# Attention scores of two heads made in one step instead of two

### What is the reference?

```python
x = L0_attn_x                                   # (8, 512, 256)
xn = _layernorm(x)
# attention, 16 heads of 16, causal, with slopes * (j - i) added to the scores
kqv = xn @ W_kqv + b_kqv
k, q, v = jnp.split(kqv, 3, axis=-1)
attn = jnp.einsum('bqhd,bkhd->bhqk', q, k) / sqrt(16)
attn = softmax(attn + where(j > i, NEG_INF, slopes * (j - i)))
y = jnp.einsum('bhqk,bkhd->bqhd', attn, v).reshape(b, s, e) @ W_proj + b_proj
# mixture: 8 experts, each takes its best 512 of 4096 tokens; a token goes to one expert
moe = sum over e of gate_e * (gelu(xn @ W1[e]) @ W2[e])
return x + y + moe
```

### What does the change do?

For rows 0 to 5 the even slot makes the products of both halves, alternating between them, into the two score banks; the odd slot makes none. The first product waits for the exponentials of both slots before, and one signal after the last product, counting two, releases both exponentials. The rest of the list (maxima, values, transposes, projections) keeps its places; rows 6 and 7 are as before. `MASKED` is 6, so the masked branch of the new function has no use here.

```diff
@@ -1467,6 +1467,36 @@
                         c0 += w
                 last.then_inc(s_made, 1)
 
+            def both_scores(n, g, k):
+                v = NSJ * (NG * n + g) + k
+                p, (_, cs, ts) = n % 2, PARTS[k]
+                if g == 0 and k == 0:
+                    pe.wait_ge(c_in[p], 64 * (n // 2 + 1))
+                if v < V_LAST + 2:
+                    after(pe, exp_made, v)
+                elif v >= V_LAST + len(LAST_BANKS):
+                    pe.wait_ge(exp_made, v - len(LAST_BANKS) + 2)
+                masked = n >= MASKED
+                if masked:
+                    apart_ = {0: 1, 1: 6, 2: 4}[ts[0]]
+                    n_b = len(ts) * len(cs)
+                    for h in range(2):
+                        for e in range(2):
+                            blocks = score_bank(v + e).rearrange("p (a n) -> p a n", n=HALF)
+                            pe.matmul(blocks[:, h:h + apart_ * (n_b - 1) + 1:apart_, :], late64[own_half(e), h, :],
+                                      id64[own_half(e), None, :].broadcast_to([HALF, n_b, HALF]),
+                                      start=(h == 0), stop=False, skip_group_check=True)
+                c0 = 0
+                for i in cs:
+                    for t in ts:
+                        w = S - t * P
+                        for e in range(2):
+                            rows = own_half(e)
+                            last = pe.matmul(score_bank(v + e)[:, c0:c0 + w], ks[rows, p, 2 * g + i, t * P:(t + 1) * P],
+                                             qs[rows, p, 2 * g + i, t * P:S], start=not masked, stop=True, skip_group_check=True)
+                        c0 += w
+                last.then_inc(s_made, 2)
+
             def with_v(G, blocks):
                 n, g = G // NG, G % NG
                 for t in blocks:
@@ -1641,7 +1671,10 @@
                         if (n, g, k) == (SPLIT - 1, 1, 0):
                             pe.wait_ge(pos_made, 2)
                             code = [experts_of(j) for j in range(-(-WORK // SLOTS))]
-                        scores(n, g, k)
+                        if n >= SPLIT:
+                            scores(n, g, k)
+                        elif k % 2 == 0:
+                            both_scores(n, g, k)
                         if n < B - 1 and u == TURN:
                             after(pe, xadd_made, TB * n - 2)
                             after(pe, tot_read, len([a for a in TOTAL_AT if a < (n, g, k)]))
```

### Where does the old version spend its time?

One profiled execution on the slowest core, in us unless ns is written; L12 is line 12 of the kernel. 1 busy time (PEld: TensorE's weight loads), 2 busy tenths in 40 slices (PEclk: granted clock), 3 DMA queues, 4 the chain that ended last, 5 costly groups with the idle time before them and its releaser, 6 DMA issues.

```text
span 563.3 us, 13118 instructions
## 1 busy us (share of the span) xinstructions
PE 482.9 (86%) x4823; PEld 282.3 (50%) x4823; DVE 418.8 (74%) x861; ACT 344.4 (61%) x648; POOL 268.5 (48%) x471
## 2 busy tenths in 40 slices
PE   1989997667787797798788897999999999889897
PEld 1446653223233343343244343447999999644454
DVE  4988748999979889779988767674665665787442
ACT  4546663137567577476457766665666666776873
POOL 3796652436636448447446988750200000067750
PEclk9999999557879999898799998999999999999999
DMA  8899987734424244234225548854644442447651
GB/s 265 278 233 244 299 287 228 287 116 147 124 71 142 75 148 143 74 114 137 84 60 178 179 155 267 314 154 95 160 132 115 104 103 62 137 154 217 216 169 38
DMA packets 97959, 91.62 MB, mean 163 GB/s; under 512 B 30856, under 2 KB 88968, under 8 KB 97888
## 3 DMA queue, kind: packets, MB, share of 16 engines
q1 hardware_dynamic: 88856, 72.56, 43.3%
q0 software_dynamic: 5152, 14.53, 8.7%
q10 hardware_dynamic: 3888, 3.70, 2.1%
HBM read 43.92 MB, written 40.50 MB: 150 GB/s over the span
## 4 chain that ended last, share of the span: by engine, by line
PE 60%; DVE 21%; ACT 7%; DMA 4%; issue 4%; POOL 3%; SPq 0%; DVEq 0%; POOLq 0%; ACTq 0%
PE ps L1485 11%; PE ps L1596 9%; DVE mx L1066 9%; PE ps L1351 9%; PE ps L1465 6%; PE ps L1586 6%; PE ps L1513 4%; ACT pr_all L963 4%; PE ps L1587 3%; DVE mx L1061 3%; PE ps L1388 2%; PE ps L1382 2%; PE ps L1495 2%; PE ps L1460 1%; ACT ysb L899 1%
## 5 line engine op out<-in xcount | busy, mean ns | idle before, releaser
L963 ACT ACTIVATE pr_all<-ps 128x512 f32<-128x512 f32 x320 | 179.3, 597 | 89.8 <-PE ps L1465 87.5
L1066 DVE TENSOR_REDUCE mx<-ps 128x2 f32<-128x768 f32 (+1 forms) x192 | 157.6, 863 | 19.1 <-PE ps L1388 17.7
L1465 PE MATMUL ps<-qs,ks 64*128 64x512 f16 (+3 forms) x512 | 106.5, 313 | 18.6 <-ACT pr_all L963 15.2
L775 POOL TENSOR_SCALAR_AFFINE_SELECT pr_all<-pr_all 128x256 f32<-128x256 f32 (+1 forms) x168 | 70.2, 445 | 92.3 <-ACT pr_all L963 91.8
L1485 PE MATMUL ps<-pr_all,vt 128*17 128x512 f32 (+1 forms) x992 | 82.2, 451 | 0.2 <-DVE yqp L1115 0.2
L1388 PE MATMUL ps<-ks,qs 64*128 64x384 f16 (+3 forms) x512 | 77.0, 331 | 0.0
L1382 PE MATMUL ps<-step,pick 64*128 64x128 bf16 (+1 forms) x640 | 55.0, 223 | 24.2 <-DVE mx L1066 18.5
L1465 PEld LDWEIGHTS ps<-qs,ks 64*128 64x128 f16 x512 | 35.8, 97 | 59.3 <-ACT pr_all L963 42.0
L814 POOL DMA_INDIRECT w_low<-sorted_results,pos x16 | 15.4, 962 | 98.1 <-SPq L567 91.2
L1382 PEld LDWEIGHTS ps<-step,pick 64*128 64x128 bf16 x640 | 28.1, 98 | 67.3 <-DVE mx L1066 34.7
L1596 PE MATMUL ps<-vt,pr_all 128*128 x312 | 57.5, 273 | 0.8 <-DVE pr_all L1266 0.7
(11 more groups left out here) (222 smaller groups left out, 911.1 us busy)
## 6 DMA issues: line engine op xcount, KB each, us to landing
qs<-q_parts SPq DMA_DIRECT2D x64, 100.0 KB
ks<-k_parts SPq DMA_DIRECT2D x64, 96.0 KB
sorted_rows<-ecmp POOLq DMA_DIRECT2D x10, 512.0 KB, 6.6
sorted_results<-pr_all SPq DMA_DIRECT2D x39, 128.0 KB, 2.0
k_parts<-pr_all SPq DMA_DIRECT2D x16, 256.0 KB, 2.8
q_parts<-pr_all SPq DMA_DIRECT2D x16, 256.0 KB, 2.9
w_h<-in_L_ffn_W_dram SPq DMA_DIRECT2D x16, 256.0 KB, 3.4
w_l<-in_L_ffn_W_dram SPq DMA_DIRECT2D x16, 256.0 KB, 3.3
```

The lines of the kernel that those rows point to most:

```text
L775: pool.affine_select(out=v, in_=v, compare_op=ALU.is_ge, fill=0.0, base=0, pattern=[[0, blocks], [1, P]], channel_multiplier=-1).then_inc( ...
L963: act.activation(dst, src, ACT.Exp, scale=SCORE).then_inc(exp_made, 1)
L1066: last = dve.tensor_reduce(mx[:, n1 % 2, :, 2 * g + c, t], ps[:, 2 * (u % 2):2 * (u % 2) + 2, c0:c0 + w], AX, ALU.max)
L1465: last = pe.matmul(dst[:, c0:c0 + w], ks[rows, p, 2 * g + i, t * P:(t + 1) * P], qs[rows, p, 2 * g + i, t * P:S], start=not masked, stop=T ...
```

### How fast was the old version?

| what | value |
|---|---|
| time, median of three runs | 566.23 us (565.36 to 568.03) |
| profiled execution | 565.08 us, span 563.3 us |
| rows 0 to 5 of attention | 119.5 to 364 us of the span |
| busy there: TensorE | 202.61 us of 244.5 |
| busy there: VectorE | 205.76 us |
| busy there: ScalarE | 157.69 us |
| granted TensorE clock there | 0.92 of full speed |
| L1465 score products, whole span | 106.5 us, 512 of them, mean 313 ns |
| L1388 products of the maxima, whole span | 77.0 us, 512 of them, mean 331 ns |
| L963 exponentials, whole span | 179.3 us, 320 of them, mean 597 ns |

### Faster or slower?

New time over old: 1.0141, so slower.

| | before | after |
|---|---|---|
| median of four runs | 565.8 us (563.94 to 568.03) | 573.65 us (571.86 to 577.11) |
| profiled execution, span | 565.08, 563.3 us | 573.79, 572.0 us |

The ratio is 1.0141, with a 95% interval of 1.0105 to 1.0177: the change makes the kernel slower by 1.4%.

The account below looks back on a forecast made before the run. Rows 0 to 5 were taken as bound partly by TensorE's list, partly by the exponentials: +25 us in 62 steps, -12 us in 58, about half of +13 us kept, +7 us. Likeliest 573 us, range 560 to 586.

Parts of the forecast that it names:

- the size of the sum: Rows 0 to 5: +25 us and -12 us give +13 us, of which about half was taken, +7 us.
- The bare hand-over: Rows 0 to 5, where exponentials bind: hand-over and score product come bare, 1.56 us a step, 0.4 to 0.5 us more.
- The saving of 0.2 us in each of the 58 steps: Rows 0 to 5, where TensorE's list binds: both heads' scores in turn cost about one head's, -12 us in all.
- 62 steps that lose 0.4 us each: Rows 0 to 5: steps where score weight loads had waited for exponentials lose about 0.4 us each, +25 us.
- the halving for VectorE: Rows 0 to 5: VectorE's maxima set the pace in some groups and hide part, so about half of +13 us.
- The way to a faster kernel: Between steps, TensorE's other work covers both exponentials, 40.7 us of waits shrink, 0.2 us a step saved: some 555 us; faster 0.27.

### Why the kernel got slower, and where the prediction held

**The main cause.** A step of the changed kernel (the scores of two heads; rows 0 to 5 have 120 steps) may begin only once both score banks are free, so the scores are no longer made under an exponential: between two steps ScalarE stands until TensorE has made new ones. That is shown by a pair of kernels in rows 0 to 5, run beside a kernel before of 566.98 us: with both heads made side by side, but a wait for each bank of its own, the kernel took 570.43 us; with the wait for both banks, 576.22 us, so 5.8 us for the wait. On the chain of work that ended last the exponentials had 4% of the span before, 5% with the heads side by side, 7% with the wait as well and 8% in the changed kernel. The wait's price shows again in row 7, which has four score banks: two kernels that make both heads together there, and differ in nothing but this wait, took 564.99 us without it and 579.85 us with it. The rest of the loss in rows 0 to 5 is the new place of the second head's scores, 3.45 us (570.43 after 566.98 us). Together that is 9.2 us; the changed kernel, which also makes the products in turn and gives one signal for both, lost 7.85 us beside its own runs of before. These two prices hold for heads that are made side by side; with the heads in their old places the same wait cost 36.0 us.

**Direction, time and the size of the sum held, the last in part by luck.** 573 us were forecast, slower, and 573.65 us were measured, +7.85 us against +7 us. Two terms inside the sum were nevertheless wrong.

**The bare hand-over: right.** The prediction put a step that exponentials pace at 1.56 us, from two exponentials in 1.09 us, a score product of 0.39 us and two hand-overs of 0.04 us. In the changed kernel such steps come every 1.57 to 1.66 us. The loss of 0.4 to 0.5 us was a little low, since exponentials that are not held up follow each other closer than the pair of 1.09 us shows: four took 2.16 us, 1.04 us for two, so a step of this kind loses 0.53 to 0.62 us.

**The saving of 0.2 us in each of the 58 steps that TensorE was taken to bind: wrong.** It was meant to come from making the two heads' products in turn, and to give 12 us back. The order gives nothing that can be told: with one head's products after the other's, and all else as in the change, the kernel took 574.69 us, and four products took 0.40 us instead of 0.39 us. TensorE did get less to do in the changed kernel, 471.5 us busy after 482.9, about what was forecast; but the idle time before its score products rose from 18.6 to 40.6 us, so the saving went into waiting. With the heads side by side and a wait for each bank of its own, the idle time hardly grew (19.7 us), but there was no saving either: busy time of score products fell from 106.5 to 91.0 us, that of TensorE as a whole was 485.8 us, and the kernel took 3.45 us more than the kernel before. So no run shows any of the 12 us in the time.

**62 steps that lose 0.4 us each, 25 us, and the halving for VectorE: the size is not confirmed.** The 62 were the waits of score weight loads for exponentials in the kernel before. With the heads side by side, as the change has them, the wait cost 5.8 us. With the heads in their old places the wait alone cost 36.0 us (602.97 us), more than the 25 us, where the second head's scores still stood behind the products of the maxima and ScalarE stood for scores 134 times in rows 0 to 5 instead of 84; the clock was lower there too (0.88 instead of 0.93). That VectorE's maxima hide half of the sum was not tested. The forecast's +7 us came out near the result because a loss was taken too large before halving and a loss was taken for a gain: that is luck.

**The way to a faster kernel**, named as the strongest chance against the forecast, was that work between two steps would cover both exponentials nearly everywhere, so that the waits of score weight loads for exponentials shrink from 40.7 us. They grew to 56.9 us over the same 226 exponentials.

The section "Performance Considerations" of the Trainium skill's page "TensorEngine Tiling (Array Packing)" says that tiling speeds up TensorE, but not the emptying of PSUM. The trace agrees: with the products of both halves overlapped, over the same 226 exponentials, TensorE's busy time fell from 202.61 us (119.5 to 364 us) to 192.26 us (119.5 to 373 us), an exponential took 597 ns before and after, and the stretch became longer. The section "Gotcha 1: PSUM Pressure" of that page of the Trainium skill says that different row tiles write to different PSUM banks. This kernel keeps to it, and no run here tries one bank for both: the two heads' scores, each from one half of the array, go to banks 4 and 5, and having to wait for both at once cost 5.8 us.

**What stays open.** The cause of the 3.45 us of the new place was not isolated. In that kernel ScalarE's copies of the values products waited 25.7 us for TensorE between 119.5 and 368 us, against 12.7 us before, which suggests that the values are held up behind the second head's wait; the changed kernel has the same sign, 21.9 us after 11.8 us. But the granted clock from 127 to 364 us was also 0.91 instead of 0.93, and the share of each was not measured. The same holds for the 5.8 us: the clock there was 0.90 with the wait and 0.91 without it. That the bare hand-over costs at full clock too is shown by steps of 1.68 us in row 7 with the added wait, where the clock was 1.00; without that wait a step took 1.01 us.

### What carries over to other kernels?

Before two products are joined into one step, count the banks they fill against the banks there are: if the step fills them all, the engine that empties them and the one that fills them take turns, and the pause between them shows in each step that the emptying engine paces. With a second pair of banks the same joining, in one row of eight, cost nothing that can be told (ratio 0.9993). Read the spacing of an engine's instructions from a stretch in which it is not held up. When there are only two banks, let each keep its own wait and release; even so, putting the heads side by side cost 3.45 us here, and keeping them apart, as before, stayed the fastest. A fall of an engine's busy time is no gain by itself: here 11.4 us less work of TensorE became 22.0 us more of waiting.

### What did the runs show of the hardware?

The overlap of the array's two halves did not need alternating products: in a step of four, two of each half, head after head took 0.40 us and in turn 0.39 us, as long as two products of one half alone (0.39 us).

A pause of TensorE can cost twice. In the trace of the kernel that makes both heads together in row 7 and waits for both exponentials, the granted clock was 1.00 from 480 to 526.4 us, 0.52 from 526.4 to 529.9 us, then 1.00 again, 0.57 from 536 to 544 us and 1.00 from 544 us; the levels are 2.4 and 1.2 GHz. Before the first fall TensorE had been busy for 1.92 us of 4.4 (522 to 526.4 us), before the second for 3.29 us of 6.4 (529.9 to 536.3 us), with no pause longer than 1.3 us. In the second slow stretch a block of 24 values products took 2.69 us, in the kernel without the wait, where the clock stayed at 1.00, 1.49 us:

```profile
540.95 2.69 PE L1512 MATMUL ps<-pr_all,vt 128*17 128x384 f32 x24
```

```profile
541.83 1.49 PE L1515 MATMUL ps<-pr_all,vt 128*17 128x384 f32 x24
```
